# Decoder block: where the attention stage adds the residual of its output products

### What is the reference?

```python
def xattn(q, k, v):                       # 16 heads
    a = softmax_attention(q @ Wq, k @ Wk, v @ Wv)
    h = layer_norm(q + a @ Wo, ln1_g, ln1_b)            # sum 1
    f = relu(h @ W1 + b1) @ W2 + b2
    return layer_norm(h + f, ln2_g, ln2_b)              # sum 2

def ffn_block(x):
    qkv = x @ in_proj_w.T + in_proj_b
    a = softmax_attention(*split(qkv))
    x = layernorm(x + (a @ out_proj_w.T + out_proj_b), ln1_g, ln1_b)   # sum 3
    return layernorm(x + hier_moe(x), ln2_g, ln2_b)
```

### What does the change do?

In the three sums, the product of the identity that put the residual `q` into the PSUM bank ahead of the output product is left out, and the output product starts the accumulation itself. `normed` on VectorE first adds the whole finished bank (128 x 512) and `q` into `x2`, releases the bank by the semaphore `cen_o` or `cen_w` then, and takes the moments and the centring from `x2`. The waits for `q` move from TensorE to VectorE, and GpSimd waits for `ln1` before it overwrites `q`.

```diff
--- before.py
+++ after.py
@@ -872,7 +872,7 @@
                 elif n == 9:
                     pool.wait_ge(ln_x1[l].s, ln_x1[l].at(i, 0))
 
-                    pool.wait_ge(mm_o[l].s, mm_o[l].at(i, -1))
+                    pool.wait_ge(ln1[l].s, ln1[l].at(i, -1))
                     pool.tensor_tensor(full(q[l]), full(x1[l]), full(pos), AD).then_inc(q_ok[l].s, 1)
 
                     pool.wait_ge(tr_x4[l].s, tr_x4[l].at(i, -1))
@@ -918,10 +918,6 @@
             def warm(bank, n):
                 for _ in range(n):
                     pe.matmul(bank[:, 0:S], ident[:, :], dw[:, W_K, 0, :], start=True, stop=True)
-
-            def residual(l, bank):
-
-                pe.matmul(bank[:, :], ident[:, :], halves(q[l]), start=True, stop=False)
 
             def by_token(l, src, w, bank, t, start=True):
 
@@ -1081,11 +1077,10 @@
                     pe.wait_ge(cx_ok[l].s, cx_ok[l].at(i, 0))
                     turn(l, ao, tr_ao)
                 elif n == 2:
-                    residual(l, pD[l])
                     pe.wait_ge(hi_ao[l].s, hi_ao[l].at(i, 0))
-                    by_token(l, th, W_O, pD[l], 0, False)
+                    by_token(l, th, W_O, pD[l], 0)
                 elif n == 3:
-                    by_token(l, th, W_O, pD[l], 1, False).then_inc(mm_o[l].s, 1)
+                    by_token(l, th, W_O, pD[l], 1).then_inc(mm_o[l].s, 1)
                 elif n == 6:
                     warm(pT[l], (4, 2)[l])
                     pe.wait_ge(ln1[l].s, ln1[l].at(i, 0))
@@ -1099,12 +1094,10 @@
                 elif n == 9:
                     by_feature(l, W_1, pD[l], 1, False).then_inc(mm_w1[l].s, 1)
                 elif n == 11:
-                    pe.wait_ge(x2b_ok[l].s, x2b_ok[l].at(i, 0))
-                    residual(l, pT[l])
                     pe.wait_ge(hi_r[l].s, hi_r[l].at(i, 0))
-                    by_token(l, th, W_2, pT[l], 0, False)
+                    by_token(l, th, W_2, pT[l], 0)
                 elif n == 12:
-                    by_token(l, th, W_2, pT[l], 1, False).then_inc(mm_w2[l].s, 1)
+                    by_token(l, th, W_2, pT[l], 1).then_inc(mm_w2[l].s, 1)
                 elif n == 16:
                     pe.wait_ge(ln3[l].s, ln3[l].at(i, 0))
                     turn(l, x4, tr_x4)
@@ -1132,12 +1125,10 @@
                     pe.wait_ge(cx_ok[l].s, cx_ok[l].at(i, 1))
                     turn(l, ao, tr_ao)
                 elif n == 2:
-                    pe.wait_ge(x4b_ok[l].s, x4b_ok[l].at(i, 0))
-                    residual(l, pD[l])
                     pe.wait_ge(hi_ao[l].s, hi_ao[l].at(i, 1))
-                    by_token(l, th, W_OB, pD[l], 0, False)
+                    by_token(l, th, W_OB, pD[l], 0)
                 elif n == 3:
-                    by_token(l, th, W_OB, pD[l], 1, False).then_inc(mm_o[l].s, 1)
+                    by_token(l, th, W_OB, pD[l], 1).then_inc(mm_o[l].s, 1)
                 elif n == 6:
                     pe.wait_ge(ln1[l].s, ln1[l].at(i, 1))
                     if goes_on(i):
@@ -1313,12 +1304,13 @@
 
             def normed(i, l, bank, gain, done, k):
 
-                moments(i, l, lambda t: bank[l][:, t * D:(t + 1) * D])
+                dve.tensor_tensor(halves(x2[l]), bank[l][:, :], halves(q[l]), AD).then_inc(done[l].s, 1)
+                dve.wait_ge(done[l].s, done[l].at(i, k))
+                moments(i, l, tile_of(x2, l))
                 for t in range(T):
-                    last = dve.scalar_tensor_tensor(x2[l][:, t, :], bank[l][:, t * D:(t + 1) * D], mv[l][:, t, 0:1],
+                    last = dve.scalar_tensor_tensor(x2[l][:, t, :], x2[l][:, t, :], mv[l][:, t, 0:1],
                                                     rows[:, gain, :], SU, MM)
-                last.then_inc(done[l].s, 1)
-                dve.wait_ge(done[l].s, done[l].at(i, k))
+                chain(last)
 
             def scaled(i, l, k, y, done, bias=None, out=None):
 
@@ -1403,11 +1395,13 @@
                 if n == 4:
 
                     dve.wait_ge(x5_w[l].s, x5_w[l].at(i, -1))
+                    dve.wait_ge(q_ok[l].s, q_ok[l].at(i, 0))
                     dve.wait_ge(mm_o[l].s, mm_o[l].at(i, 0))
                     normed(i, l, pD, R_XG1, cen_o, 0)
                 elif n == 5:
                     scaled(i, l, 1, x2, ln1, bias=R_XB1)
                 elif n == 13:
+                    dve.wait_ge(x2b_ok[l].s, x2b_ok[l].at(i, 0))
                     dve.wait_ge(mm_w2[l].s, mm_w2[l].at(i, 0))
                     normed(i, l, pT, R_XG2, cen_w, 0)
                 elif n == 14:
@@ -1430,6 +1424,7 @@
 
             def last(i, l, n):
                 if n == 4:
+                    dve.wait_ge(x4b_ok[l].s, x4b_ok[l].at(i, 0))
                     dve.wait_ge(mm_o[l].s, mm_o[l].at(i, 1))
                     normed(i, l, pD, R_FG1, cen_o, 1)
                 elif n == 5:
```

### What does the profiler show before the change?

One profiled execution on the slowest core, in us unless ns is written; L12 is line 12 of the kernel. 1 busy time (PEld: TensorE's weight loads), 2 busy tenths in 40 slices (PEclk: granted clock), 3 DMA queues, 4 the chain that ended last, 5 costly groups with the idle time before them and its releaser, 6 DMA issues. The chain is left out here.

```text
span 858.9 us, 12272 instructions
## 1 busy us (share of the span) xinstructions
PE 677.9 (79%) x4144; PEld 446.9 (52%) x4144; DVE 500.9 (58%) x1304; ACT 247.0 (29%) x373; POOL 187.8 (22%) x214
## 2 busy tenths in 40 slices
PE   5851668889888888988888888888888743799991
PEld 4740545555555555555555555555555433466660
DVE  3885254745647455574664737546473546288884
ACT  2210114324143241424414234241422310133231
POOL 0001511112020110202101121110111000467654
PEclk9985669899999998999999899989989675799995
DMA  3390824060532305242233252212405017322200
GB/s 110 99 295 25 281 55 95 2 123 16 86 75 51 74 21 105 47 84 46 52 74 66 60 86 52 44 45 37 87 2 87 15 48 265 111 68 88 80 30 9
DMA packets 56755, 66.50 MB, mean 77 GB/s; under 512 B 7279, under 2 KB 49972, under 8 KB 56313
## 3 DMA queue, kind: packets, MB, share of 16 engines
q1 hardware_dynamic: 43240, 47.00, 22.4%
q10 hardware_dynamic: 10512, 10.62, 5.5%
q0 software_dynamic: 2944, 8.13, 3.1%
HBM read 31.64 MB, written 9.31 MB: 48 GB/s over the span
## 5 line engine op out<-in xcount | busy, mean ns | idle before, releaser
L1343 DVE TENSOR_REDUCE a_nmax<-wide 128x4 f32<-128x1024 f32 x128 | 150.9, 1215 | 53.2 <-PE wide L971 52.5
L849 POOL TENSOR_TENSOR a_rstd<-a_var,nhalf 128x2 f32<-128x2 f32 x40 | 27.9, 698 | 483.0 <-DVE a_var L1308 483.0
L1194 ACT ACTIVATE a_E<-wide 128x1024 f32<-128x1024 f32 x128 | 123.4, 1016 | 21.8 <-PE wide L971 21.4
L132 PE MATMUL bank<-a_th,dw 128*128 128x256 f32 x320 | 99.5, 454 | 11.5 <-DVE a_x L1318 8.1
L971 PE MATMUL wide<-a_K,a_Q 48*128 48x256 f32 x512 | 68.8, 359 | 28.3 <-DMA a_Q<-a_stage 15.7
L1167 ACT ACTIVATE a_th<-bank 128x512 f32<-128x512 f32 x48 | 28.7, 597 | 197.8 <-PE bank L914 197.8
L132 PE MATMUL bank<-dw,a_th 128*128 128x256 f32 x320 | 84.3, 396 | 0.0
L132 PEld LDWEIGHTS bank<-a_th,dw 128*128 128x128 f32 x320 | 64.9, 218 | 34.2 <-issue 15.9
L971 PE MATMUL wide<-a_Q,a_K 50*128 50x256 f32 x512 | 62.1, 333 | 20.1 <-ACT a_E L1194 10.7
L971 PEld LDWEIGHTS wide<-a_K,a_Q 48*128 48x128 f32 x512 | 43.3, 212 | 65.7 <-issue 36.1
L132 PEld LDWEIGHTS bank<-dw,a_th 128*128 128x128 f32 x320 | 59.6, 198 | 24.2 <-ACT a_th L1167 10.5
(11 more groups left out here) (263 smaller groups left out, 1015.3 us busy)
## 6 DMA issues: line engine op xcount, KB each, us to landing
a_K<-a_stage SPq DMA_DIRECT2D x64, 128.0 KB, 3.5
a_Q<-a_stage SPq DMA_DIRECT2D x64, 128.0 KB, 4.7
w<-in_w_dram SPq DMA_DIRECT2D x1, 4096.0 KB
a_K<-a_stage ACTq DMA_DIRECT2D x32, 128.0 KB, 3.0
a_Q<-a_stage ACTq DMA_DIRECT2D x32, 128.0 KB, 4.4
xc_d<-a_x SPq DMA_DIRECT2D x16, 256.0 KB, 4.5
m_w<-in_w_dram SPq DMA_DIRECT2D x1, 4096.0 KB, 21.0
dw<-in_wall_dram SPq DMA_DIRECT2D x9, 256.0 KB, 5.2
```

The lines of the kernel that those rows point to most:

```text
L132: last = pe.matmul(out, left[c], right[c], start=(start and c == 0), stop=(stop and c == n - 1))
L849: pool.tensor_tensor(rstd[l][:, :], var[l][:, :], nhalf[:, 0:T], ALU.pow).then_inc(rs_ok[l].s, 1)
L1194: act.activation(Ex[g % 2][:, kt, :, :], pW[r % 2][:, :].rearrange("p (h s) -> p h s", h=4), ACT.Exp, scale=HD ** -0.5).then_inc(ex.s, 1)
L1343: dve.tensor_reduce(nmax[l][:, t, :].rearrange("p (h c q e) -> p h q c e", h=HALVES, c=C, q=2)[:, jj // 2, jj % 2, :, :], pW[r % 2][:, :]. ...
```

### How fast was the old version?

| | |
|---|---|
| median of 3 executions | 865.9 us (864.53 to 871.21) |
| span of the profiled execution, first to last instruction | 858.9 us (its own time is not listed apart) |
| TensorE matmuls, busy | 677.9 us (79%) |
| VectorE busy | 500.9 us (58%) |
| ScalarE busy | 247.0 us (29%) |
| GpSimd busy | 187.8 us (22%) |
| granted TensorE clock, mean over the span | 0.892 |
| stretch 287 to 324 us: TensorE, VectorE busy | 32.36, 22.19 of 37 us, clock 1.00 |
| stretch 324 to 361 us: TensorE, VectorE busy | 33.08, 20.59 of 37 us, clock 0.86 |

### What happened to the run time?

Change in run time: +3.3%.

The changed kernel takes 895.6 us (median of 4, 891.08 to 904.03) against 868.1 us (median of 4): the ratio is 1.0333, 95% interval 1.0271 to 1.0395. It is slower, outside the forecast range.

The account below looks back on a forecast made before the run. TensorE was taken as busy for most of each attention, with VectorE setting the pace right behind an output product. Terms summed to +1 us, plus about 3 us for the clock: 870 us, range 857 to 884.

Parts of the forecast that it names:

- the clock as a term of +3 us: Attention stage: TensorE, idle where the identity product stood and longer before the turn, falls to half speed; about 3 us added.
- The direct delay of the eight first sums: Behind cross-attention, eight VectorE additions, about 0.75 us each, delay an exposed layer norm and the reductions behind it: 6 us.
- The earlier release of the bank at the eight third sums: Behind self-attention, earlier release cuts about 1 us of the next key product's wait, against 0.75 us reductions delay: gain 2 us.
- The removed identity products of the sixteen attention sums: Ahead of the attentions' output products, sixteen removals in the shade of ScalarE's copy give about 0.1 us each, 1 us.
- The feed-forward sum, -4 us for its identity products and +2 us for its additions: At the second feed-forward product, eight removals among ready work save 0.5 us each, 4 us; eight additions cost 0.25 each, 2.
- The direct terms: All three sums, without the clock: -1 - 4 + 6 + 2 - 2 = +1 us.

### Why was the prediction wrong?

The main cause of the slowdown is the addition of 0.69 us that VectorE makes between the finished output product and everything behind it. At the first sum (behind cross-attention) it lengthens the chain from the product to TensorE's transposition of the normed sum from 3.07 to 3.95 us. At the first and the third sum (behind self-attention) it delays the reductions to maxima, for which the next scores wait. TensorE idles longer there and its clock falls to half speed. With products that nobody reads put on TensorE ahead of that transposition and into the wait for the reductions, at a chain of the same 3.95 us, the granted clock of the attention stage returned from 0.88 to the old 0.94, and 20.0 of the 29.6 us that the stage had lost came back. The whole kernel's loss shrank from 3.3% to 1.2%. So about two thirds of the loss is the clock and one third, 9.6 us, the delay itself, less what the left-out products give.

What the delay is at a steady clock shows in attentions that ran wholly at full speed (stretch, length, busy time of TensorE, its weight loads, VectorE, ScalarE and GpSimd, clock, DMA share, GB/s). First one with the first sum, of before and of the kernel with the filled waits; then one with the third sum, of before and of the changed kernel with only the feed-forward sum put back into PSUM:

```profile
580.83:617.47 36.64, 32.58 (x222) 20.88 (x222) 22.28 (x51) 11.86 (x16) 5.87 (x6) 1.00 0.23 47
```
```profile
439.13:476.14 37.01, 32.02 (x221) 20.98 (x221) 23.63 (x53) 11.86 (x16) 6.19 (x6) 1.00 0.31 64
```
```profile
397.88:431.25 33.37, 28.29 (x213) 18.27 (x213) 19.73 (x43) 13.11 (x19) 3.92 (x4) 1.00 0.27 57
```
```profile
260.39:294.56 34.17, 27.62 (x211) 18.01 (x211) 20.41 (x44) 13.10 (x19) 4.08 (x4) 1.00 0.26 56
```

In the first pair of stretches, the start of the output product and the transposition of the normed sum, of before and with the filled waits:

```profile
584.52 1.98 PE L132 MATMUL bank<-dw,a_th 128*128 128x256 f32 x8
...
589.68 0.66 PE L914 MATMUL bank<-ident,a_x 128*128 128x128 f32 x4 [0.39 <-DVE a_x L1331]
```
```profile
442.82 1.99 PE L132 MATMUL bank<-dw,a_th 128*128 128x256 f32 x8 [0.69 <-ACT a_th L1159]
...
448.90 0.66 PE L914 MATMUL bank<-ident,a_x 128*128 128x128 f32 x4 [0.43 <-DVE a_x L1324]
```

- **The step that failed: the clock as a term of +3 us.** The prediction named this mechanism and its place, but priced it as an afterthought. It went by the delays and never asked how near to a fall the kernel already was: half speed came up right behind these waits in the trace of before (0.50 from 336 to 340 us), while other attentions stayed at 1.00. In the changed kernel TensorE idled 0.56 us longer ahead of the transposition, and the time at half speed went from about 66 to about 139 us. The term measured 20 us.
- **The direct delay of the eight first sums, +6 us: right in kind, a little small.** The chain grew by 0.88 us instead of 0.75 us. In the first pair of stretches the transposition of the normed sum comes 9.77 us after the start instead of 8.85 us: 0.92 us late, so some 7 us for eight (an estimate from this pair).
- **The earlier release of the bank at the eight third sums, a gain of 2 us: wrong in sign.** The wait was moved, not removed. The 8.1 us of waits for the release vanished, but the waits for the maxima rose from 11.9 to 23.7 us. The prediction let TensorE gain 1 us and set VectorE's delay of 0.75 us against it. But VectorE worked without a gap from the addition through the reductions there, so only its delay counted: in the second pair of stretches the attention is 0.80 us longer, some 6 us for eight (an estimate).
- **The removed identity products of the sixteen attention sums, -1 us (sixteen times 0.1 us would be 1.6): nothing.** That they stood in the shade of ScalarE's copy was right: in the first pair of stretches the output product starts 3.69 us after the start with and without them (in the second pair after 3.70 and 3.69 us), and TensorE's waits for that copy rose from 3.5 to 16.0 us.
- **The feed-forward sum, -4 us for its identity products and +2 us for its additions: better than forecast at full clock.** In the first pair of stretches the delay of 0.92 us at the transposition has shrunk to 0.37 us at the end of the attention: 0.55 us came back, some 4 us for eight (an estimate), and the additions took nothing of it. At the kernel's own clock this gain did not show: with this sum alone returned to PSUM the kernel took 1.033 times the time of before, as with the full change.
- **What the removed products do to the clock was not in the sum.** With the 24 products taken away, nothing added and the residual left out, the kernel took 0.8% longer (interval 0.0 to 1.7%), at a clock of 0.91 in the stage instead of 0.94. And with unread products of the same size in their places, the changed kernel's loss shrank from 3.3% to 2.5%. Products that nobody waits for still held some of the clock.

The direct terms, -4 + 7 + 6 = +9 us where the prediction had +1 us, come close to the 9.6 us that were left with the waits filled. The larger part of the miss is the clock, 20 us where it had 3.

On the clock's price, the Trainium skill (TensorE: Matmul & The Clock Gate, Terms) puts the loss at the throttled time times the missing share of the clock. By that estimate the 72 us (139 - 67) less at half speed, in the run with the waits filled, are worth 36 us. The run shows 20 us, and the measurement decides; that part of the half-speed time passed where another engine set the pace anyway is likely, but no run shows it.

What stays open: how the 0.8% of the missing products splits between the attention sums and the feed-forward sum, and how the 20 us split between the two waits, which were filled together. The stretches come from one execution each, and the clock of one kernel varies: seven executions of before took 858.4 to 875.0 us at mean clocks of 0.904 to 0.876. The shares of two thirds and one third are therefore rough.

### What carries over to other kernels?

Work that is moved from a busy engine to a less busy one is not priced by the engines' busy shares: ask which chain it joins, and whether the busy engine waits at the end of it. Ahead of a change that lengthens TensorE's waits, look in the stretches of the trace for falls of the granted clock behind the same waits. If some are there already, give the clock a full term of its own: here it was twice the delay. A few products that nobody reads, put in the wait, are a cheap test of how much of a loss is the clock: here they gave back 20.0 of 29.6 us.

### What did the runs show of the hardware?

GpSimd's power of 128 x 2 elements, which stands between the moments and the scaling, became slower though its code is the same. All its executions (ns: min/median/max), before, after, and in the changed kernel with only the feed-forward sum put back into PSUM:

```profile
L849 POOL TENSOR_TENSOR a_rstd<-a_var,nhalf x40: 690/701/716, 98.4 to 696.4; 128x2 f32<-128x2 f32 x40
```
```profile
L849 POOL TENSOR_TENSOR a_rstd<-a_var,nhalf x40: 688/864/867, 99.8 to 729.3; 128x2 f32<-128x2 f32 x40
```
```profile
L849 POOL TENSOR_TENSOR a_rstd<-a_var,nhalf x40: 688/701/870, 98.8 to 728.3; 128x2 f32<-128x2 f32 x40
```

The centring on VectorE, which runs beside it, took its input from PSUM before and takes it from SBUF now, with the gain from SBUF as well. VectorE then waits 0.27 us for the power ahead of the scaling, which is part of the 0.88 us. The Trainium skill (Advanced Engine Details and Errata, GPSIMD Details) says that GpSimd shares an interface with VectorE and conflicts with instructions of VectorE that have two SBUF inputs. The trace agrees in kind, with 0.16 us more for one power. After the change 24 of the 40 powers take about 0.86 us, as many as there are changed norms. With the feed-forward sum back in PSUM only 16 do, and the eight of that sum are back at 0.70 us. So the longer power goes with the norm that reads from SBUF. That run took the addition away together with the centring from SBUF, so that it is the centring is the likely reading and not shown alone.
